# Rolling 24 of the 32 unrolled attention batches of a transformer block into a hardware loop

## The edit

`batches` is called once by each of the five engines. Before, it emitted all 32 steps. After, it emits the steps of batches 0 to 2, then a hardware loop of eight iterations with three steps each (batches 3 to 26), then the steps of batches 27 to 31. Inside the loop the batch's number is `r * NBUF + u` with r in a register of the engine, and so are the counts that its waits compare with, and VectorE's offsets into X, mv and rstd. Operations, tiles and their order are the same.

```diff
         def batches(eng, step):
 
 
-            for i in range(B):
+            for u in range(NBUF):
+                step(u, 0, u, 3)
+            with eng.Fori(1, B // NBUF - 1) as r:
+                for u in range(NBUF):
+                    step(r * NBUF + u, r, u, 3)
+            for i in range(B - 2 - NBUF, B):
                 step(i, i // NBUF, i % NBUF, min(3, B - 1 - i))
```

## What the kernel has to compute

```python
x = x + attn(layernorm(x))       # q = x Wq; latent = x Wkv; k, v = latent Wk_up, latent Wv_up
                                 # softmax(mask(q k / 8)) v, then Wout
x = x + ffn(layernorm(x))
...
h = gelu(einsum('nd,edh->neh', xf, w1) + b1)
y = einsum('neh,ehd->ned', h, w2) + b2
out = (y * norm_g[:, None, None]).sum(axis=1)   # norm_g: top softmax gate of the token, over itself + 1e-6
```

## The kernel as it stood

| | |
|---|---|
| median of three executions | 1016.64 us (1014.21 to 1018.0) |
| profiled execution, its own time | 1014.21 us |
| its span | 1012.5 us |
| TensorE matmul busy | 955.6 us, 94% |
| TensorE weight loads busy | 764.6 us, 76% |
| VectorE busy | 811.7 us, 80% |
| ScalarE busy | 641.4 us, 63% |
| GpSimd busy | 521.9 us, 52% |
| stacking one piece of q_hi by DMA, issue to landing | 2.4 us (median of 256) |

### One profiled run, no edit

How to read it: one execution, slowest core, us unless ns; L and a number is a source line. 1 busy time by engine, 2 the same in 40 slices (tenths; PEclk the granted TensorE clock), 3 DMA queues, 4 the chain that set the end, 5 groups by cost and what they waited for, 6 DMA issues and landing times. The chain is left out here.

```text
span 1012.5 us, 23852 instructions
## 1 busy us (share of the span) xinstructions
PE 955.6 (94%) x7758; PEld 764.6 (76%) x7758; DVE 811.7 (80%) x3277; ACT 641.4 (63%) x989; POOL 521.9 (52%) x483
## 2 busy tenths in 40 slices
PE   5489999999999999999999977999999999999997
PEld 4467777787777777777778655888888888888886
DVE  4679989898989898989888865677777777777775
ACT  2135555464545464645546455788888888888886
POOL 2137857575767676766757556433333333333330
PEclk9999999999999999999999988999999999999999
DMA  9624545545454545454544510000000000000000
GB/s 271 156 66 108 138 118 128 129 117 132 122 128 113 137 121 135 114 142 107 137 120 114 121 45 22 1 11 12 12 19 11 10 10 10 10 10 10 10 11 21
DMA packets 55206, 81.26 MB, mean 80 GB/s; under 512 B 9828, under 2 KB 40580, under 8 KB 55108
## 3 DMA queue, kind: packets, MB, share of 16 engines
q1 hardware_dynamic: 51892, 78.96, 30.9%
q10 hardware_dynamic: 3216, 1.07, 0.4%
HBM read 7.64 MB, written 4.19 MB: 12 GB/s over the span
## 5 line engine op out<-in xcount | busy, mean ns | idle before, releaser
L576 DVE CUSTOM_DVE_ANT_0 scores_q<-scores_q,mask 128x128 f32<-128x128 f32 x1008 | 323.5, 393 | 6.1 <-PE scores_q L886 3.1
L668 DVE TENSOR_TENSOR Qstack<-probs,Qstack 128x512 fp32r<-128x512 f32 x256 | 176.8, 691 | 91.3 <-ACT probs L514 89.9
L451 ACT ACTIVATE probs<-scores_k 128x1536 f32<-128x1536 f32 x126 | 183.0, 1452 | 65.6 <-PE scores_k L898 64.8
L978 PE MATMUL bank<-Qstack 128*128 128x512 f32 x768 | 218.2, 392 | 4.2 <-DVE Qstack L668 4.1
L324 POOL TENSOR_SCALAR_AFFINE_SELECT probs<-probs 128x512 f32<-128x512 f32 x256 | 159.1, 646 | 53.2 <-ACT probs L451 53.1
L978 PEld LDWEIGHTS bank<-Qstack 128*128 128x128 f32 x768 | 143.4, 189 | 37.9 <-issue 7.0
L512 ACT ACTIVATE Qstack<-scores_q,b_col 128x512 fp32r<-128x512 f32 x192 | 132.5, 690 | 42.7 <-PE scores_q L971 28.0
L441 ACT ACTIVATE O<-bank 128x256 f32<-128x256 f32 x128 | 49.2, 386 | 161.9 <-PE bank L912 128.6
L576 DVE DVE_READ_ACCUMULATOR2_ANT qmax<- 128x1 f32 x1024 | 142.9, 140 | 0.7
L514 ACT ACTIVATE probs<-scores_q,b_col 128x512 f32<-128x512 f32 x192 | 130.8, 681 | 0.0
L971 PE MATMUL scores_q<-q_hi,Qstack 128*128 128x512 f32 x384 | 123.0, 401 | 0.0
(11 more groups left out here) (160 smaller groups left out, 1708.9 us busy)
## 6 DMA issues: line engine op xcount, KB each, us to landing
Qstack<-q_hi SPq DMA_DIRECT2D x256, 128.0 KB, 2.4
Qstack<-q_lo SPq DMA_DIRECT2D x128, 128.0 KB, 2.5
rdb<-rden SPq DMA_DIRECT2D x128, 128.0 KB, 2.1
out<-probs SPq DMA_DIRECT2D x16, 256.0 KB, 2.3
w_raw<-in_L_ffn_w SPq DMA_DIRECT2D x1, 1024.0 KB, 11.1
X<-in_L_attn_x_bld SPq DMA_DIRECT2D x1, 768.0 KB, 6.9
probs<-in_L_attn_Wq SPq DMA_DIRECT2D x1, 512.0 KB, 4.5
probs<-in_L_attn_Wout SPq DMA_DIRECT2D x1, 512.0 KB, 8.3
```

The lines of the kernel that those rows point to most:

```text
L451: act.activation(Pr[(NG * u + t) % PR][:, 0:PG], bank[:, :, :].rearrange("p a q -> p (a q)"), ACT.Exp).then_inc(exp_done, 1)
L576: ins = dve.tensor_tensor_reduce(part, part, late, 1.0, MASKED, ALU.add, ALU.max, qmax[:, G * t + j, min(a_, 1):min(a_, 1) + 1])
L668: dve.tensor_tensor(h_lo[k % NH], hid[k % NH], h_hi[k % NH].bitcast(F32), ALU.subtract).then_inc(hlo_done, 1)
L978: ins = pe.matmul(sum_banks[u][:, :], ws[:, k, :], hs[k % NH], start=(k == 0 and m == 0), stop=(k == HC - 1 and m == 2))
```

## Expected

TensorE was taken to set the pace of the 32 batches. 1016.6 us plus 3 for register waits plus 4 for jumps gave about 1023 us, range 1011 to 1042.

## Measured

The edit cost 3.2% of the run time.

The changed kernel took 1049.65 us (median of four, 1049.11 to 1051.67) against 1017.32 us before (1014.21 to 1020.92). The ratio is 1.032, with a 95% interval of 1.0283 to 1.0357: slower by some 32 us, outside the range of the forecast.

The account below looks back on a forecast made before the run.

Parts of the forecast that it names:

- That nothing gets shorter, and that slower (0.50) is likelier than no change (0.42): Whole kernel: nothing on the path becomes shorter, no gain beyond noise; chances 0.08 faster, 0.42 same, 0.50 slower.
- Waits with counts from a register: Batches 3 to 26: waits comparing with a loop-register count lengthen TensorE's issue waits, 4 to 7 us, taken as 3 us.
- A jump may cost a fetch of VectorE's code: Seven backward jumps of the attention loop: if VectorE's body doesn't stay, each waits for one code transfer, about 2.4 us.
- The price of a jump, 1.2 us: At each of seven jumps: a 2.4 us transfer, 1.2 us of it inside VectorE's wait for the sums; 8 us in all.
- Halving for the chance that the body stays: Seven backward jumps: their 8 us halved to 4 us, since VectorE's body may stay resident.
- The rival that TensorE fetches as well: At the seven jumps: TensorE refetches code too, 7 x 2.4 us more, near 1040 us; no chance of its own given.

## Review

### Why the prediction was wrong

**The main cause.** VectorE's loop body, three attention batches long, is not kept by the engine from one iteration to the next. At each of seven backward jumps VectorE stood still for 3.5 to 3.8 us while two blocks of its code were fetched. About 2.5 us of that held up TensorE, which sets the pace; and as TensorE sat idle for 2.7 us, its granted clock fell to half for some 6 us of the next batch, which cost another 2.4 us. Seven times 4.9 us is 34 us, and the kernel went from 1017.32 to 1049.65 us. With VectorE alone put back to straight code it took 1014.32 us against 1016.57 us before; with VectorE's body shortened to 214 instructions from 334 (by leaving out part of the row maxima) no gap was left, and no code was fetched from 200 to 450 us; with the same short work padded to 358 instructions, by some that only count, they were back and cost 22 us.

**That nothing gets shorter, and that slower (0.50) is likelier than no change (0.42):** right. Straight code was streamed in without a gap ahead of VectorE's reciprocal, the place where the loop put one. With the other four engines looped and VectorE straight the ratio to the kernel before was 0.9973 (0.9945 to 1.0001), so what a loop could gain is a few microseconds at most.

**Waits with counts from a register, put at 3 us:** mis-sized, it is nil or nearly so. That same run was not slower. TensorE's waits for issue ahead of the scores of the first heads were 17.8 us before and 11.0 us in the changed kernel. Batches in the loop of all five engines that stand clear of a jump took 17.22 us against 17.13 us; over 24 batches even that is 2 us.

**A jump may cost a fetch of VectorE's code:** right in kind, the mechanism was named and given half a chance. The reading of the code queues that stood behind it was wrong. One queue carries TensorE's code (0.87 MB in 53 blocks before, 16 KB each), the other that of all the other engines (0.37 MB in 45 blocks, 8 KB each), and the latter's 17 blocks in 250 us of straight code were all laid to VectorE, as three and a half blocks for a body of three batches. With only VectorE streaming, that queue brought 11 blocks in 250 us, so three batches of VectorE are about 2.3 blocks of straight code. They were not kept all the same, while the feed-forward loop's 183 instructions on VectorE were; and TensorE's body, longer than four blocks of its own queue, was kept. Block counts told the sizes but not what each engine holds, and no row of the kernel before could tell it, since its one loop was shorter. The Trainium skill, "Runtime: NRT & Kernel Launch", section "Instruction fetch mechanics", says that TensorE holds four times the code of most engines, and that a taken branch to a place outside the two blocks held stalls until its block is fetched. The trace agrees: in the loop TensorE's queue was silent and the other brought 23 blocks in 250 us. The page's 512 instructions for the other engines, taken alone, would have let this body stay, and its blocks are of 16 KiB where VectorE's came in 8 KB; 334 instructions did not stay, and the measurement decides. Which blocks the engine holds at a jump, no run shows.

**The price of a jump, 1.2 us (one transfer of 2.4 us, less the 1.2 us that VectorE waits there anyway):** this is the step that failed. First, the gap was priced as one transfer's issue-to-landing time. It measured 3.6 us, with two blocks fetched one after the other, so 2.4 to 2.5 us were exposed and not 1.2 us. Some five blocks are fetched per iteration (23 in 250 us, an iteration being 56.5 us), about twice the 2.3 of the straight code. Second, the sum took a stall of VectorE as a delay that ends with it. TensorE's clock was left out, and that is half of the loss:

```profile
337.05:356.81 19.76, 17.87 (x168) 15.01 (x172) 15.43 (x74) 9.08 (x13) 11.72 (x13) 0.83 0.43 108
```

This is the batch behind a jump in the changed kernel: no engine stands still for code in it, yet it takes 19.76 us at a mean granted clock of 0.83. With 12 needless matmuls put where TensorE had idled, VectorE's gap was the same 3.6 us, but the clock stayed at full and that batch took 17.22 us; the kernel fell from 1049.65 to 1032.83 us (ratios to the kernel before of 1.032 and 1.018).

**Halving for the chance that the body stays:** 4 us was a mean of two outcomes, and neither. With the fetch certain, and both prices right, the term is 7 x 4.9 = 34 us, and the sum 1017 + 34 = 1051 us, against 1049.65 us measured. The range reached up to 1042 us to take in a fetch by TensorE as well; a second cost behind each fetch had no room in it.

**The rival that TensorE fetches as well:** it did not, for its code queue is silent in the loop.

**What stays open:** why the jump needed two blocks one after the other where the gap was 3.6 us, and one where it was 3.0 us (with six batches to an iteration on VectorE, and with the padded body). Where the body lies against the blocks may differ between them; it was not tried by itself. The length between 214 and 334 instructions at which a body ceases to stay was not looked for either.

### What to carry to other kernels

Before rolling a tuned stretch into a loop, count each engine's instructions in the body and find a loop in the profile that is at least as long on the same engine; one that stays shows no code fetched while it runs. If a body is too long on one engine, leave that engine straight (with VectorE straight and the others looped the kernel took 1014.32 us) or put more work between jumps; on VectorE six batches to an iteration in place of three cut the loss from 32 to 11 us. And price a stall at what it makes the bounding engine do: one of 2.7 us on TensorE cost the same again through its clock, which useless matmuls in the idle time gave back.

### What the runs showed of the hardware that was not expected

- A backward jump of VectorE out of a 334-instruction body cost a gap of 3.5 to 3.8 us, with two blocks of code fetched in it; with six batches in the body, or with 358 instructions, it was 3.0 to 3.2 us with one block. Bodies of 214 and 183 instructions jumped back without a gap. TensorE, ScalarE, GpSimd and SyncE jumped back with no code fetched for them: with VectorE's body short, no block at all came between 200 and 450 us.
- Fetches exceed the body: about 5 blocks an iteration, where three batches of straight VectorE code were about 2.3.
- After 2.7 us of idle time TensorE, fully busy before, ran at the 1.2 GHz level for about 6 us (340 to 346 us in the timeline); a matmul of 256 columns took 0.21 us from start to start in place of 0.12 us. Filled with 2.9 us of matmuls, the same place showed a clock of 1.00 throughout.
